# Attention's probabilities times values: whole fp32 products on four 32-column tiles in place of products of split parts

## The chip, the cores and the metric

One core of one Trainium2 chip runs the kernel. The metric is the time of one execution on the device, in microseconds. Three runs before the change took 622.23, 622.97 and 624.82 us, median 622.97.

## The reference

A block of a gated cross-attention model: two batches of 1024 queries of 256 numbers attend to a context of 154 rows with 16 heads of 16 numbers; then every token passes one shared and two of eight routed feed-forward networks.

```python
qp = (q @ Wq.T + bq).reshape(b, t_q, h, d // h).transpose(0, 2, 1, 3)
kp = (k @ Wk.T + bk).reshape(b, t_kv, h, d // h).transpose(0, 2, 1, 3)
vp = (v @ Wv.T + bv).reshape(b, t_kv, h, d // h).transpose(0, 2, 1, 3)
scores = jnp.einsum('bhqd,bhkd->bhqk', qp, kp) / jnp.sqrt(jnp.float32(d))
scores = jnp.where(mask, -jnp.inf, scores)
attn = jax.nn.softmax(scores, axis=-1)
out = jnp.einsum('bhqk,bhkd->bhqd', attn, vp)
...
x = x + jnp.tanh(g_xattn[0]) * attention(_layernorm(x), ctx_1024, ctx_1024, mask, ...)
x = x + jnp.tanh(g_ffn[0]) * mixture_of_experts(_layernorm(x), ...)
```

The change concerns one line of it, `attn` times `vp`.

## The kernel before

The kernel is written in plain Bass: each engine has its own program (`@block.sync` for the DMA queue, `gpsimd`, `tensor`, `scalar`, `vector`), each is worked off in the order in which it is written, and semaphores tie them together. There is no scheduler. Where an operand must be exact to fp32, it is split into a high part (rounded to the type fp32r) and a low part (the rest, by a subtraction on VectorE), and a product becomes three fp32r matmuls: high by high, high by low, low by high.

The attention stage goes over 8 groups of 256 queries (4 for each batch). A group has 12 units: two halves of 8 heads (`hf`), two tiles of 128 queries (`j`), and 3, 3 and 2 heads at a time. For a unit `u`, TensorE (PE) computes the scores of its heads into one of three PSUM banks (`scores`, lines 705 to 708: three products and the mask), VectorE (DVE) takes their maxima (line 1151), and ScalarE (ACT) writes the exponentials to `prob` with the sums (line 954). The probabilities of a half lie behind one another: 8 heads by 154 keys are 1232 columns, cut into 10 chunks of 128 (the last has 80), so a chunk holds pieces of one or two heads. Three units behind, in unit `u`, PE turns the chunks that belong to unit `u - 3` (`turn`, line 721; 4, 4 and 2 chunks) into the banks `turned`; ACT copies them to `pt_hi` (`turned_hi`, line 966), and one unit later DVE writes the rest to `pt_lo` (`turned_lo`, line 1160). The semaphore `t_hi` goes from ACT to DVE, `t_free` from DVE back to PE.

The values are not stored per head but as "blocks": a table of 1280 rows (key positions of the eight heads behind one another) by 128 columns (8 heads of 16 numbers), zero except where a row's head meets its own columns. SyncE (SP) writes zeros over a DRAM table, then the values at their places, then loads it to `vs`; this is done for high and low parts, for two batches and two halves. So one matmul of a chunk, 128 rows by 128 columns of `vs` against 256 columns of `pt`, adds that chunk to all eight heads' outputs; most of its weights are zeros. `pv` issues them: three for each of the 10 chunks, 30 for each half of a group, into `products_pv`. For the first half they stand in three pieces: chunks 0 to 3 at the end of the group, 4 to 6 behind unit 0 of the next group and 7 to 9 behind unit 2 (`PV_FIRST`); for the second half behind units 6, 7 and 8 of the next group (`PV_SECOND`).

Around them PE also does, in every group: the turned and normalized queries and their product with Wq for the next group (behind unit 6, and ahead of unit 11, line 665), the turned output of the group before (behind unit 10, needing ACT's copy `ot` in unit 9), and for the router the turned `y2` (behind unit 1) and its logits (behind unit 3, line 756). All of these go through one bank, `misc`, passed around by `m_free`.

In the first group DVE also adds the bias to the values (`v_f` and `vr_f`), ACT makes `v_hi` and `vr_hi`, and DVE `v_lo` and `vr_lo` (`work_ahead`), which SP waits for. After the attention stage, the feed-forward networks take the rest of the time; the change doesn't touch them.

## Time and profile before

| what | value |
| --- | --- |
| runs, median (lowest to highest) | 622.97 us (622.23 to 624.82) |
| the profiled execution's own time | 620.35 us |
| its span, first to last instruction | 618.6 us |
| its mean granted TensorE clock | 0.986 |
| busy share of PE, DVE, ACT | 94%, 84%, 64% |
| the attention stage | from about 21 to about 230 us |

Engines are PE (matmul), PEld (weight load, beside PE), DVE (VectorE), ACT (ScalarE), POOL (GpSimd) and SP (SyncE). A timeline's row has start, duration, engine, line, operation, output and inputs, the shape of the weights (rows*columns of the array) and of the moving operand, and in brackets how long the engine had been idle and what it waited for. A PE matmul's duration includes the way through the array, which overlaps with the next one's: the pace is seen from one start to the next. The granted clock is 1.00 at 2.4 GHz.

### The profile page before, as it was taken

To read this page: it belongs to the slowest core of one execution; us is meant where nothing else is said; L and a number is where in the kernel's file an instruction comes from. 1 tells how busy PE (TensorE), PEld (TensorE's weight loads), DVE (VectorE), ACT (ScalarE), POOL (GpSimd) and SP (SyncE) were. 2 spreads that over 40 slices of the span, in tenths; PEclk is the share of its full clock that TensorE was granted. 3 is DMA by queue.
4 is the path that set the end of the run, shared out by engine and by line. 5 is a ranking of instruction groups with operands and counts; after the bars stand their busy time and mean duration, and the time that the engine had idled before them with its cause. 6 is when DMAs were issued, how large, how long until landed. Compare 5 with 4: busy or idle time off the path is not lost.

```text
span 618.6 us, 14341 instructions
## 1 busy us (share of the span) xinstructions
PE 582.5 (94%) x4621; PEld 563.5 (91%) x4621; DVE 521.4 (84%) x1160; ACT 396.5 (64%) x1177; POOL 157.7 (25%) x186
## 2 busy tenths in 40 slices
PE   5788999999999988899999999999999999999994
PEld 4578898998988988899999999999999999999993
DVE  3787888788889779894999899899899899899688
ACT  2577787877878874222776776676677677677240
POOL 2211000000000001200344445445455455352100
PEclk9969999999999999899999999999999999999998
DMA  8896000037000111026365666775775775771362
GB/s 230 251 251 167 31 19 19 1 102 226 12 17 1 35 34 36 19 69 221 108 235 201 228 239 195 230 251 173 240 242 182 241 247 178 220 240 35 119 213 94
DMA packets 81116, 90.53 MB, mean 146 GB/s; under 512 B 15353, under 2 KB 72057, under 8 KB 80953
## 3 DMA queue, kind: packets, MB, share of 16 engines
q1 hardware_dynamic: 76665, 79.86, 40.2%
q0 software_dynamic: 4416, 10.24, 5.6%
q8 instruction: 18, 0.29, 0.2%
q14 instruction: 17, 0.14, 0.1%
HBM read 75.81 MB, written 16.10 MB: 149 GB/s over the span
## 4 chain that ended last, share of the span: by engine, by line
PE 56%; issue 31%; DVE 8%; POOL 1%; SPq 1%; DMA 1%; ACT 1%; POOLq 0%; ACTq 0%; DVEq 0%
PE scores L844 19%; PE products_pv L858 14%; PE turned L858 14%; PE turned L844 6%; PE turned L830 2%; DVE X L1544 1%; DMA mask_i<-in_mask_BxSxS_ik_dram 1%; DVE ht_lo L1344 1%; DVE pj_lo L1323 1%; POOL kb L575 1%; PE misc L906 1%; DVE negmax L1151 0%; ACT kb L943 0%; DVE ht_hi L1338 0%; DVE X L1355 0%
## 5 line engine op out<-in xcount | busy, mean ns | idle before, releaser
L954 ACT ACTIVATE prob<-scores,negmax 128x154 f32<-128x154 f32 x256 | 97.5, 394 | 42.4 <-DVE negmax L1151 36.0
L1054 ACT ACTIVATE h_f<-scores,b_now 128x256 f32<-128x256 f32 x186 | 78.2, 472 | 59.5 <-PE scores L844 39.8
L982 ACT ACTIVATE pj_hi<-raw_pj 128x512 fp32r<-128x512 f32 x100 | 60.2, 628 | 68.9 <-PE turned L858 68.9
L844 PE MATMUL scores<-rows_turned_hi,fc_hi 128*128 128x256 f32 x372 | 104.0, 279 | 0.0
L844 PE MATMUL scores<-rows_turned_hi,fc_lo 128*128 128x256 f32 x372 | 103.6, 279 | 0.0
L844 PE MATMUL scores<-rows_turned_lo,fc_hi 128*128 128x256 f32 x372 | 103.6, 278 | 0.0
L1344 DVE TENSOR_TENSOR ht_lo<-h_f,ht_hi 128x512 fp32r<-128x512 f32 x124 | 85.7, 691 | 3.4
L858 PE MATMUL products_pv<-pj_hi,ht_hi 128*128 128x256 f32 x248 | 73.5, 296 | 2.9 <-DVE ht_lo L1344 2.5
L600 POOL DMA_INDIRECT rows<-x_rows,src_row x46 | 48.3, 1051 | 88.1 <-issue 47.4
L858 PE MATMUL products_pv<-pj_lo,ht_hi 128*128 128x256 f32 x248 | 70.6, 284 | 0.0
L858 PE MATMUL products_pv<-pj_hi,ht_lo 128*128 128x256 f32 x248 | 70.5, 284 | 0.0
L844 PEld LDWEIGHTS scores<-rows_turned_hi,fc_hi 128*128 128x128 f32 x372 | 70.5, 190 | 0.0
L858 PE MATMUL turned<-pj_hi,ht_hi 128*128 128x256 f32 x248 | 70.0, 282 | 0.0
L858 PE MATMUL turned<-pj_lo,ht_hi 128*128 128x256 f32 x248 | 70.0, 282 | 0.0
L858 PE MATMUL turned<-pj_hi,ht_lo 128*128 128x256 f32 x248 | 69.9, 282 | 0.0
L844 PEld LDWEIGHTS scores<-rows_turned_lo,fc_hi 128*128 128x128 f32 x372 | 69.9, 188 | 0.0
L844 PEld LDWEIGHTS scores<-rows_turned_hi,fc_lo 128*128 128x128 f32 x372 | 69.8, 188 | 0.0
L1151 DVE TENSOR_REDUCE negmax<-scores 128x3 f32<-128x462 f32 (+1 forms) x96 | 55.5, 579 | 16.9 <-PE scores L708 16.2
L1338 DVE CAST ht_hi<-h_f 128x512 fp32r<-128x512 f32 x124 | 55.3, 446 | 14.8 <-ACT h_f L1054 14.0
L1198 DVE TENSOR_TENSOR fc_lo<-raw_fc,fc_hi 128x512 fp32r<-128x512 f32 x100 | 66.2, 682 | 0.9
L1323 DVE TENSOR_TENSOR pj_lo<-raw_pj,pj_hi 128x512 fp32r<-128x512 f32 x100 | 66.6, 688 | 0.1
L567 POOL TENSOR_TENSOR rstd<-veps,neg_half 128x2 f32<-128x2 f32 x16 | 11.2, 703 | 210.4 <-DVE veps L1118 210.4
(197 smaller groups left out, 1726.1 us busy)
## 6 DMA issues: line engine op xcount, KB each, us to landing
raw_pj<-in_L_ffn_Wproj_dram SPq DMA_DIRECT2D x46, 512.0 KB, 5.0
raw_fc<-in_L_ffn_Wfc_dram SPq DMA_DIRECT2D x23, 1024.0 KB, 5.0
v_blocks_hi<-zeros SPq DMA_DIRECT2D x4, 640.0 KB, 7.3
v_blocks_lo<-zeros SPq DMA_DIRECT2D x4, 640.0 KB, 7.8
vs_hi<-v_blocks_hi SPq DMA_DIRECT2D x4, 640.0 KB, 4.8
vs_lo<-v_blocks_lo SPq DMA_DIRECT2D x4, 640.0 KB, 6.6
z_of_choice<-z_rows SPq DMA_DIRECT2D x4, 640.0 KB, 7.1
X<-in_x_dram SPq DMA_DIRECT2D x8, 256.0 KB, 5.4
```

The lines of the kernel that those rows point to most:

```text
L600: nc.gpsimd.indirect_dma_start(out=xr[:, i, :], out_offset=None, in_=x_rows, in_offset=bass.IndirectOffsetOnAxis(ap=src_row[:, BT * t + i: ...
L830: last = nc.tensor.transpose(x_bank[:, (k * BT + i) * P:(k * BT + i + 1) * P], xr[:, i, k * P:(k + 1) * P], ident[:, :])
L844: last = mm(h_bank[p][:, c * BN:(c + 1) * BN], w[:, k, hid], xx[:, k, :], start=k == 0 and i == 0, stop=k == KC - 1 and i == 2)
L858: last = mm(y_bank[i][:, 0:D], h[:, c, i * P:(i + 1) * P], w[slot][:, c, :], start=c == 0 and j == 0, stop=c == HC - 1 and j == 2)
L954: last = A(prob[:, n, h * KV:(h + 1) * KV], s_bank[u % S_BANKS][:, (h - h0) * KV:(h - h0 + 1) * KV], ACT.Exp, bias=negmax[:, par, j, hf, h ...
L982: A(pj_hi[slot][:, 2 * p:2 * p + 2, :], raw_pj[slot][:, 2 * p:2 * p + 2, :], ACT.Copy).then_inc(pj_his, 1)
L1054: last = A(h_f[:, p, c, :], h_bank[p][:, c * BN:(c + 1) * BN], ACT.Gelu_apprx_tanh, bias=b1_now[:, par, 2 * p + c:2 * p + c + 1])
L1151: V.tensor_reduce(negmax[:, par, j, hf, h0:h0 + nh], s_bank[u % S_BANKS][:, 0:nh * KV].rearrange("p (h k) -> p h k", k=KV), axis=AX.X, op= ...
L1198: V.tensor_tensor(fc_lo[:, :, cols], raw_fc[slot][:, :, cols], fc_hi[:, :, cols].bitcast(FP32), ALU.subtract)\
L1323: V.tensor_tensor(pj_lo[slot][:, chunks, :], raw_pj[slot][:, chunks, :], pj_hi[slot][:, chunks, :].bitcast(FP32), ALU.subtract)\
L1338: V.tensor_copy(ht_hi[:, pair, :], h_f[:, p]).then_inc(dv, 1)
L1344: V.tensor_tensor(ht_lo[:, pair, :], h_f[:, p], ht_hi[:, pair, :].bitcast(FP32), ALU.subtract).then_inc(h_ready, 1)
```

## The change

Probabilities and values are no longer split. `pt` and `vs` are whole fp32, and a matmul of whole fp32 takes the place of three. Only the columns of the heads that a chunk holds are used: the 128 columns of the blocks are cut into four tiles of 32 (a pair of heads each), and `PV_ROUNDS` lists for each half 13 products (tile, chunk), in rounds of four with four different tiles; tile 2 has four products, the others three. A product has weights of 32 columns and writes 32 partitions of `products_pv`.

The products of a half stand in one piece: the first half's at the end of the group, behind unit 11, the second half's behind unit 5 of the next group. Of the turned chunks, ACT copies those of the banks 0 and 2, DVE those of bank 1 (the middle four chunks); the semaphore `t_hi` is gone and `t_free` is one for each bank. `v_hi`, `vr_hi`, `v_lo` and `vr_lo`, the tables of low parts, their zeros, writes and loads are gone.

```diff
-PV_FIRST = {0: (4, 7), 2: (7, 10)}
-PV_SECOND = {6: (0, 4), 7: (4, 7), 8: (7, 10)}
+PV_ROUNDS = [[(0, 0), (1, 2), (2, 4), (3, 7)], [(0, 1), (1, 3), (2, 5), (3, 8)], [(0, 2), (1, 4), (2, 6), (3, 9)], [(2, 7)]]
+PV_PARTS = [sum(p == t for r in PV_ROUNDS for p, _ in r) for t in range(4)]
+PV_FIRST, PV_SECOND = 11, 5
+DVE_BANK = 1
...
-        vx = [nc.dram_tensor(f"v_blocks_{n}", [B, HALVES, NCH * P, P], FP32, kind="Internal").ap() for n in ("hi", "lo")]
+        vx = nc.dram_tensor("v_blocks", [B, HALVES, NCH * P, P], FP32, kind="Internal").ap()
...
-            def pv(hf, c0, c1):
-
-                for c in range(c0, c1):
-                    r = CHROWS[c]
-                    for i, (v, p) in enumerate(((vs[0], pt_hi), (vs[1], pt_hi), (vs[0], pt_lo))):
-                        last = mm(pv_bank[:, hf * GN:(hf + 1) * GN], v[0:r, hf, c, :], p[0:r, hf, c, :],
-                                  start=c == 0 and i == 0, stop=c == NCH - 1 and i == 2)
-                if c1 == NCH:
-                    last.then_inc(pv_done, 1)
-
-            def pv_inputs(b, hf, turned):
-
-                pe.wait_ge(ld_v[hf], b * 32 + 32)
-                pe.wait_ge(t_free, turned + T_BANKS)
+            def pv_inputs(b, hf, steps):
+
+                pe.wait_ge(ld_v[hf], b * 16 + 16)
+
+                for i in range(T_BANKS):
+                    pe.wait_ge(t_free[i], steps + 1)
+
+            def pv(hf):
+
+                seen = [0] * len(PV_PARTS)
+                for r in PV_ROUNDS:
+                    for t, c in r:
+                        k = CHROWS[c]
+                        last = mm(pv_bank[t * 32:(t + 1) * 32, hf * GN:(hf + 1) * GN], vs[0:k, hf, c, t * 32:(t + 1) * 32], pt[0:k, hf, c, :],
+                                  start=seen[t] == 0, stop=seen[t] == PV_PARTS[t] - 1)
+                        seen[t] += 1
+                last.then_inc(pv_done, 1)
...
-                    if u in PV_FIRST and before:
-                        pv(0, *PV_FIRST[u])
-                    if u in PV_SECOND and before:
-                        if PV_SECOND[u][0] == 0:
-                            pv_inputs(b_before, 1, g * UNITS)
-                        pv(1, *PV_SECOND[u])
+                    if u == PV_SECOND and before:
+                        pv_inputs(b_before, 1, g * STEPS)
+                        pv(1)
...
-                pe.wait_ge(ot_done, g + 1)
-                pv_inputs(b, 0, g * UNITS + UNITS // 2)
-                pv(0, 0, PV_FIRST[0][0])
+                    if u == PV_FIRST:
+                        pe.wait_ge(ot_done, g + 1)
+                        pv_inputs(b, 0, g * STEPS + STEPS // 2)
+                        pv(0)
...
-            def turned_lo(g, v):
+            def turned(g, v):
                 n, i, hf, j = unit(v)
+                if i != DVE_BANK:
+                    return
                 c0, m = CHUNKS[i]
-                dve.wait_ge(t_hi, g * UNITS + v + 1)
-                for r, a, z in rows(c0, m):
-                    cols = slice(j * P, (j + 1) * P)
-                    last = V.tensor_tensor(pt_lo[0:r, hf, a:z, cols],
-                                           t_bank[v % T_BANKS][0:r, (a - c0) * P:(z - c0) * P].rearrange("p (c q) -> p c q", q=P),
-                                           pt_hi[0:r, hf, a:z, cols].bitcast(FP32), ALU.subtract)
-                last.then_inc(t_free, 1)
+                if j == 0:
+
+                    dve.wait_ge(pv_done, g * 2 + hf + 1)
+                dve.wait_ge(t_full, g * UNITS + v + 1 + UNITS - NB + 1)
+                V.tensor_copy(pt[:, hf, c0:c0 + m, j * P:(j + 1) * P],
+                              t_bank[v % T_BANKS][:, 0:m * P].rearrange("p (c q) -> p c q", q=P)).then_inc(t_free[i], 1)
```

On ACT `turned_hi` becomes `turned`, which skips bank 1 and writes `pt`; the tail of the stage calls `pv(1)` once, and no `pv(0)`.

How the order moves, first on PE, from the last unit of the first group into the next one. Before, the products of a chunk (`products_pv`, three each) stand around the next group's first scores:

```order
L708 MATMUL scores<-mask_big,ident_r 128x308
L721 MATMUL turned<-ident,prob 128x128
L721 MATMUL turned<-ident,prob 80x128
L730 MATMUL products_pv<-pt_hi,vs_hi 128x256
L730 MATMUL products_pv<-pt_hi,vs_lo 128x256
L730 MATMUL products_pv<-pt_lo,vs_hi 128x256
...
L705 MATMUL scores<-kb,q_hi 128x462
...
L708 MATMUL scores<-mask_big,ident_r 128x462
L730 MATMUL products_pv<-pt_hi,vs_hi 128x256
L730 MATMUL products_pv<-pt_hi,vs_lo 128x256
L730 MATMUL products_pv<-pt_lo,vs_hi 128x256
...
L721 MATMUL turned<-ident,prob 128x128 x4
```

After the change the thirteen products of the half stand in one row, ahead of those scores:

```order
L700 MATMUL scores<-mask_big,ident_r 128x308
L713 MATMUL turned<-ident,prob 128x128
L713 MATMUL turned<-ident,prob 80x128
L730 MATMUL products_pv<-pt,vs 32x256 x13
L697 MATMUL scores<-kb,q_hi 128x462
...
L700 MATMUL scores<-mask_big,ident_r 128x462
L713 MATMUL turned<-ident,prob 128x128 x4
```

The piece that stood behind the next group's scores has moved ahead of them, and the turned probabilities follow the scores directly.

Then DVE, in the second unit of the first group, where it prepares the values. Before (`v_f`, `vr_f` are the values, `negmax` the maxima of a unit):

```order
L1282 TENSOR_TENSOR v_f<-turned,bv_row 128x256 x2
L1282 TENSOR_TENSOR vr_f<-turned,bv_row 26x256 x2
L1151 TENSOR_REDUCE negmax<-scores 128x3
L1287 TENSOR_TENSOR v_lo<-v_f,v_hi 128x512
L1287 TENSOR_TENSOR vr_lo<-vr_f,vr_hi 26x512
L1288 CAST wr_parts<-wr_raw 128x2x8
L1289 TENSOR_TENSOR wr_parts<-wr_raw,wr_parts 128x2x8
L1151 TENSOR_REDUCE negmax<-scores 128x2
```

After:

```order
L1267 TENSOR_TENSOR v_f<-turned,bv_row 128x256 x2
L1267 TENSOR_TENSOR vr_f<-turned,bv_row 26x256 x2
L1135 TENSOR_REDUCE negmax<-scores 128x3
L1270 CAST wr_parts<-wr_raw 128x2x8
L1271 TENSOR_TENSOR wr_parts<-wr_raw,wr_parts 128x2x8
L1135 TENSOR_REDUCE negmax<-scores 128x2
```

The two subtractions between the second and the third unit's maxima are gone; the casts of the router's weights stay.

On ACT at the same place, before (`prob` are the exponentials):

```order
L943 ACTIVATE kb<-k_lo,head_rows 128x154 x8
L954 ACTIVATE prob,psums<-scores,negmax 128x154 x6
L989 ACTIVATE v_hi<-v_f 128x512
L989 ACTIVATE vr_hi<-vr_f 26x512
L954 ACTIVATE prob,psums<-scores,negmax 128x154 x5
L966 ACTIVATE pt_hi<-turned 128x4x128
L954 ACTIVATE prob,psums<-scores,negmax 128x154 x3
L966 ACTIVATE pt_hi<-turned 128x4x128
```

After:

```order
L934 ACTIVATE kb<-k_lo,head_rows 128x154 x8
L945 ACTIVATE prob,psums<-scores,negmax 128x154 x11
L959 ACTIVATE pt<-turned 128x4x128
L945 ACTIVATE prob,psums<-scores,negmax 128x154 x5
L959 ACTIVATE pt<-turned 128x128
L959 ACTIVATE pt<-turned 80x128
```

The two copies behind the first six exponentials are gone, and so is the split of bank 1's chunks, which DVE takes.

## Rows read from the trace of the kernel before

**Rows 1.** The page, part 1, engine PE: busy us, share of the span, instructions.

```profile
PE 582.5 (94%) x4621; PEld 563.5 (91%) x4621; DVE 521.4 (84%) x1160; ACT 396.5 (64%) x1177; POOL 157.7 (25%) x186
```

**Rows 2.** Stretches: length, each engine's busy us (instructions), granted clock, DMA share, GB/s.

```profile
20.90:45.27 24.37, 17.83 (x88) 14.94 (x89) 19.71 (x42) 15.14 (x66) 3.67 (x3) 0.79 0.84 220
69.70:197.01 127.31, 123.18 (x901) 115.62 (x901) 107.30 (x290) 102.60 (x430) 6.93 (x10) 1.00 0.16 48
```

**Rows 3.** Timeline of PE, starts of the q product: start, us, engine, line.

```profile
69.70 0.39 PE L665 MATMUL misc<-rows_turned_hi,wq_hi 128*128 128x256 f32 x1 [0.46 <-DVE att L1179]
197.01 0.39 PE L665 MATMUL misc<-rows_turned_hi,wq_hi 128*128 128x256 f32 x1 [0.44 <-DVE att L1179]
```

**Rows 4.** Timeline of PE, twelve products of one piece, first one and what follows.

```profile
110.34 0.28 PE L730 MATMUL products_pv<-pt_hi,vs_hi 128*128 128x256 f32 x1
111.76 0.49 PE L656 MATMUL misc<-ident,rows 128*128 128x128 f32 x3
```

**Rows 5.** Line 688: its answer (ns min/median/max), its narrow shape (mean ns), its timeline.

```profile
L688 PEld LDWEIGHTS turned<-wv_t,ctx_t x16: 101/146/190, 16.7 to 19.9; 128*128 128x128 f32 x8, 128*26 128x26 f32 x8
L688 PE MATMUL turned<-wv_t,ctx_t x16: 379/379/483, 16.7 to 20.1; 128*128 128x256 f32 x8, 128*26 128x256 f32 x8
...
L688 PE MATMUL turned<-wv_t,ctx_t 128*26 128x256 f32 x8 | 1.9, 381 | 0.0
...
16.67 1.99 PE L688 MATMUL turned<-wv_t,ctx_t 128*128 128x256 f32 x8
18.59 1.91 PE L688 MATMUL turned<-wv_t,ctx_t 128*26 128x256 f32 x8
20.43 0.28 PE L693 MATMUL products_pv<-ident,b_rows 72*128 72x72 f32 x1
```

**Rows 6.** Timelines of PE, VectorE and ScalarE in one even group, around misc's uses.

```profile
102.49 0.33 PE L656 MATMUL misc<-ident,y 128*128 128x128 f32 x1 [0.29 <-DVE y L1123]
105.07 0.69 DVE L1130 TENSOR_TENSOR y2t_lo<-misc,y2t_hi 128x512 fp32r<-128x512 f32 x1 [0.41 <-ACT y2t_hi L932]
106.12 0.17 PE L756 MATMUL misc<-wr_parts,y2t_hi 128*128 128x16 f32 x1
117.47 0.62 ACT L973 ACTIVATE ot<-products_pv 128x512 f32<-128x512 f32 x1
118.97 0.60 PE L746 MATMUL misc<-ident,ot 128*128 128x128 f32 x4
```

**Rows 7.** Groups of one shape on VectorE: busy us, mean ns, idle before.

```profile
L1160 DVE TENSOR_TENSOR pt_lo<-turned,pt_hi 128x512 fp32r<-128x512 f32 x8 | 5.5, 684 | 0.1
...
L1262 DVE COPY ctx_t<-turned 128x308 f32<-128x308 f32 x1 | 0.5, 467 | 0.0
```

**Rows 8.** Timelines of VectorE and of ScalarE, first group, units 1 and 2.

```profile
23.93 0.62 DVE L1151 TENSOR_REDUCE negmax<-scores 128x3 f32<-128x462 f32 x1
26.36 0.69 DVE L1287 TENSOR_TENSOR v_lo<-v_f,v_hi 128x512 fp32r<-128x512 f32 x1 [1.81 <-ACT v_hi L989]
27.86 0.47 DVE L1151 TENSOR_REDUCE negmax<-scores 128x2 f32<-128x308 f32 x1
...
25.70 0.63 ACT L989 ACTIVATE v_hi<-v_f 128x512 fp32r<-128x512 f32 x1
28.36 0.39 ACT L954 ACTIVATE prob<-scores,negmax 128x154 f32<-128x154 f32 x1 [1.53 <-DVE negmax L1151]
```

**Rows 9.** Timeline of PE, end of the first group.

```profile
45.98 0.36 PE L730 MATMUL products_pv<-pt_hi,vs_hi 128*128 128x256 f32 x1
48.99 0.47 PE L705 MATMUL scores<-kb,q_hi 128*128 128x462 f32 x1 [1.35 <-DVE q_lo L1135]
```

**Rows 10.** Timelines of PE and VectorE, end of the attention stage.

```profile
227.63 0.41 PE L721 MATMUL turned<-ident,prob 128*128 128x128 f32 x2 [1.03 <-DVE pt_lo L1160]
229.17 0.30 PE L830 MATMUL turned<-ident,rows 128*128 128x128 f32 x1 [0.70 <-issue]
...
227.00 2.07 DVE L1160 TENSOR_TENSOR pt_lo<-turned,pt_hi 128x128 fp32r<-128x128 f32 x6
```

More of the change, by code:

```diff
@@ L170, in tmp @@
             return early.enter_context(nc.sbuf_tensor(name, shape, dt))
-        v_hi = tmp("v_hi", [P, B, D], FP32R)
-        v_lo = tmp("v_lo", [P, B, D], FP32R)
-        vr_hi = tmp("vr_hi", [KVR, B, D], FP32R)
-        vr_lo = tmp("vr_lo", [KVR, B, D], FP32R)
         v_f = tmp("v_f", [P, B, D])
@@ L291, in build @@
         t_full = sem("t_full")
-        t_hi = sem("t_hi")
-        t_free = sem("t_free")
+        t_free = [sem(f"t_free_{i}") for i in range(T_BANKS)]
         pv_done = sem("pv_done")
@@ L397, in zero_v @@
                 def zero_v(b):
[L398 to L401 removed]
+                    for h in range(HALVES):
+                        sp.dma_start(vx[b, h].rearrange("(p c a) f -> p c (a f)", p=P, a=D // P),
+                                     zeros[:, :].unsqueeze(1).to_broadcast([P, NCH * P // D, D])).then_inc(vx_zero[b], 16)
                 def blocks_of_v(b):
[L405 to L410 removed]
+                    sp.wait_ge(vx_zero[b], 16 * HALVES)
+                    for hf in range(HALVES):
+                        for src, r0, n in ((v_f, 0, P), (vr_f, P, KVR)):
+                            dst = bass.AP(vx.tensor, vx[b, hf].offset + r0 * P, [[P, n], [KV * P + HD, HH], [1, HD]])
+                            sp.dma_start(dst, src[:, b, hf * P:(hf + 1) * P].rearrange("p (h f) -> p h f", h=HH)).then_inc(vx_in[b], 16)
                     sp.wait_ge(vx_in[b], VX_WRITES)
@@ L982, in pj_high @@
                 A(pj_hi[slot][:, 2 * p:2 * p + 2, :], raw_pj[slot][:, 2 * p:2 * p + 2, :], ACT.Copy).then_inc(pj_his, 1)
-            def work_ahead(u):
-                if u == 1:
-                    for i, (f, h) in enumerate(((v_f, v_hi), (vr_f, vr_hi))):
-                        act.wait_ge(v_added, i + 1)
-                        A(h[:, :, :], f[:, :, :], ACT.Copy).then_inc(v_hi_ready, 1)
             def body(g, par, before, more, shared_fc=False):
@@ L1014, in body @@
                         base += 1
-                    if not before:
-                        work_ahead(u)
                     if u >= LATE_T or before:
-                        turned_hi(g, u - LATE_T)
+                        turned(g, u - LATE_T)
             for i, w in ((1, wk_t), (2, wv_t)):
@@ L1076, in _ @@
             for u in range(LATE_T):
-                turned_hi(GROUPS, u - LATE_T)
+                turned(GROUPS, u - LATE_T)
             hi_of(y2t_hi[:, :, :], M_ALL - 5)
@@ L1284, in work_ahead @@
                 if u == 1:
-                    for i, (f, h, l) in enumerate(((v_f, v_hi, v_lo), (vr_f, vr_hi, vr_lo))):
-                        dve.wait_ge(v_hi_ready, i + 1)
-                        V.tensor_tensor(l[:, :, :], f[:, :, :], h[:, :, :].bitcast(FP32), ALU.subtract).then_inc(v_ready, 1)
                     link(V.tensor_copy(wr_parts[:, :, 0, :], wr_raw[:, :, :]))
```

47 lines of the change are left out of this document (17 added, 30 removed).

## The prediction

> **What bounds the kernel now.** Read the page's first part, then a table of stretches, then TensorE's timeline. PE is busy 94% of the span [rows 1]. The change lies in the attention stage, which ends near 230 us. In its even part, 69.70 to 197.01, PE is busy 123.18 of 127.31 us at a granted clock of 1.00, VectorE 107.30 and ScalarE 102.60 [rows 2]: PE sets the pace, the others have a sixth and a fifth of slack. Its q product starts at 69.70 and, five groups on, at 197.01 [rows 3], so a group of 256 queries takes 25.46 us. The reader is to see in [rows 4] what probabilities times values cost in it: twelve matmuls from 110.34 to the next work at 111.76, 0.118 us each. (Durations overlap; starts are what counts.) Thirty in each half group make 3.55 us, 16 halves 56.8 us, all on PE's path. At the stage's start it is otherwise: from 20.90 to 45.27 PE is busy 17.83 of 24.37 us, at a mean clock of 0.79 [rows 2], and the chain runs through VectorE.
>
> **The products.** Removed per half: 30 matmuls of split parts, 3.55 us. Added: 13 products, one for each chunk and the pairs of heads that it touches, on four tiles of 32 columns. The trace has whole-fp32 products in line 688, eight of them, recorded as 16 instructions: a whole product is two matmuls with two weight loads. Half of those have 26 columns of weights, and stand for a 32-column tile [rows 5]: eight instructions take 1.91 us, of which the last's own duration is 0.38, so (1.91 - 0.38)/7 = 0.219 us from start to start, no less than with 128 columns. A narrow product alone is not cheaper: 2 x 0.22 = 0.44 us. What decides is how much of a product lies beside the next one, on another tile. No row of before has two tiles at work. The bounds: nothing overlaps, 13 x 0.44 = 5.7 us; or all of a round of four, so that tile 2 with its four products ends last, 4 x 0.44 = 1.76 us. In between: matmuls start in program order, as in every row of the timeline, and the program puts both matmuls of a product one behind the other. The second must wait for its own tile; the first of the next tile can start beside it, but not before it. That is 0.22 us per product, 13 x 0.22 + 0.22 = 3.08 us. I take this.
>
> To it come the changes of shape. From 16.67 to 18.59 eight instructions at 0.219 and the first weights (0.483 - 0.379 = 0.10, the longest less the shortest) leave 0.07 us; from 18.59 to 20.43, leaving the narrow shape, 1.84 - 1.75 = 0.09 [rows 5]. Both together I take at 0.2 per half. The Trainium skill, "TensorEngine Tiling (Array Packing)", section Key Properties, has a change of tiling mode drain TensorE; a full drain by the gap between duration and pace in these rows would be 0.38 - 0.22 = 0.16 us, 0.32 for both, and the sum would be 2 us longer; the trace shows about half.
>
> The first weights of the next tile may show too: nothing (hidden), 0.016 us (the narrow shape's first load, 8 x (0.381 - 0.379)), or the shortest load's whole 0.101 us [rows 5]. I take 0.01, between the first two, since the narrow rows themselves show almost none. 3.08 + 0.2 + 0.13 = 3.4 us per half, 0.15 less than now: **-2.4 us** in 16 halves (-4.3 to 0 for loads of nothing to 0.02).
>
> **What the lumps uncover.** Today's products stand in six pieces, behind units 11, 0, 2, 6, 7 and 8; then they stand in two, behind 11 and 5. The pieces covered waits. The router's matmuls at 106.12 need y2t_lo, ready at 105.07 + 0.69 = 105.76 [rows 6]: slack 0.36, and nine matmuls (1.06 us) go from ahead of them, so up to 0.7 us of wait. The turned outputs at 118.97 need ScalarE's copy, ready at 117.47 + 0.62 = 118.09 [rows 6]: slack 0.88, and the two pieces of 1.06 us behind units 7 and 8 go; but ScalarE, with less to copy, comes earlier too, and I put 0.2 us (between 0 and 1.24). The other way, the 0.29 us that PE waits for y [rows 6] goes, since the lump of 3.4 replaces 21 matmuls (2.48 us) there. Net 0.4 us a group, seven groups: **+2.8 us** (0 to 7).
>
> **VectorE and ScalarE** lose, per group, four 512-column copies on ScalarE and on VectorE all subtractions (eight of 0.684 and eight short ones); VectorE gains four copies of 128x512, between 0.467 (a copy of 308 columns) and 0.684 [rows 7]. Both engines are hidden in the even part, so I count it at nothing there; it keeps them from binding if PE gets faster.
>
> At the start they are the path. VectorE finishes the second unit's maxima at 23.93 + 0.62, waits 1.81 us for v_hi, subtracts, and only at 27.86 takes the third unit's maxima; ScalarE makes v_hi and vr_hi from 25.70 and waits 1.53 us for these maxima until 28.36 [rows 8]. All of it goes, and two small casts (0.3 us) remain. ScalarE's next exponentials are then held by its own exponentials of the unit before, which end where v_hi starts, 25.70: 28.36 - 25.70 = 2.66. **-2.7 us** (0, if something else holds the first group, to -6.4: a mean clock of 0.79 is 42% of the stretch at the lower level, 1.2 GHz, instead of 2.4; of PE's 17.83 busy us 7.5 would fall there, and half of these, 3.7 us, is the most that a clock that stays up gives back).
>
> At the end of the first group PE waits 1.35 us for q_lo, after twelve product matmuls (1.4 us) [rows 9]. There the lump has 3.4: the wait is covered, **-1.2 us** (0 to -1.35).
>
> At the stage's end PE waits 1.03 us for pt_lo and then 0.70 for all of it, six subtractions of 2.07 us in a row on VectorE [rows 10]. Copies split over two engines take their place: **-1.5 us** (-0.5 to -1.7); VectorE's long chain behind it starts that much earlier.
>
> The value blocks move half the bytes through SyncE's queue, with fewer writes and no zeros for low parts. The first products at 45.98 don't wait for them today, so this is worth nothing; with v ready earlier nothing queued behind is later.
>
> **The sum.** -2.4 + 2.8 - 2.7 - 1.2 - 1.5 = -5.0 us against the profiled execution's own 620.35: 615.35. The median of the runs shown is 622.97, 2.6 above, so I predict 618.0. The forecast's own range, with the bounds of its terms, is 610 to 625.
>
> **Rivals.**
> 1. All four tiles run at once; a product's second matmul doesn't hold the others back. A half is 1.76 + 0.2 = 1.95 us, 1.6 less; 16 halves -25.6. The outside terms give -5.4, the shorter lumps uncover 2.8 and about 3 more, as ScalarE's slack shrinks: -25 us, 598. For it: the rounds name four different tiles, and nothing but order ties them. Against: the adjacent pair. 
> 2. Slower: tiles take turns, each product waiting for the one before. Place: the 16 lumps; price 13 x 0.44 + 0.2 = 5.9 us, 2.35 more than 3.55; 16 x 2.35 = 37.6, less 5.4, plus 2.8, then less some 2 as longer lumps cover more: +33, 656. It decides from the pace at which a half costs 0.16 more than now: (3.71 - 0.42)/13 = 0.253 us per product, not far above my 0.23. For it: every whole product in the trace goes this way, if on one tile. Chance 0.14.
> 3. Tiles overlap, but each new tile's weights are loaded in the open: 0.101 more per product [rows 5], 13 x 0.101 = 1.31 a half less the 0.13 counted, 16 x 1.18 = 18.9 us: 637. Against it stands that loads are hidden in the narrow rows. Chance 0.08.
>
> **From this the numbers.** My forecast 0.50, other causes 0.04. About 0.5% is what a measurement here tells from no change: 619.9 to 626.1. Of the forecast's chance two thirds lie below, a quarter within. Faster: 0.33 + 0.24 = 0.57; same: 0.12 + 0.02 = 0.14; slower: 0.14 + 0.08 + 0.05 + 0.02 = 0.29. The range 592 to 638 takes in the first and third rival and leaves out the second and edges.
>
> **What would show it.** In the timeline, 26 matmuls of 32 columns a half: first matmuls of neighbouring products 0.22 us apart (mine), nearly together in a round (rival 1), or 0.44 apart (rival 2). Between the turned probabilities and the next scores, 3.4, 1.95 or 5.9 us. The q product's starts 25.5, 23.1 or 30 us apart. v_lo's wait gone and the third unit's exponentials near 25.7. Waits of PE before the router's matmuls where there are none now. I am wrong if the group's period leaves 24.9 to 26.2 us, or if the first group's gain is taken back before the first products.

## The result, and the profile after

The changed kernel takes 605.28 us (605.03 to 607.49), the kernel before, on the same chip, 623.75 us: a ratio of 0.971 with an interval of 0.968 to 0.975. It is faster by 18.5 us, where 5.0 was predicted; the time lies inside the range on record, and below the forecast's own range of 610 to 625. The profiled execution of the changed kernel is its slowest, 607.49 us, and that of the kernel before, 620.35 us, lies under all its timed runs. So the two traces differ by 12.9 us only: 14.8 us less from the first scores (20.90 and 22.72) to those of the last unit (221.13 and 208.18), nothing behind them, and 1.8 us more ahead of the first ones. The other twelve traces have their first scores at 21.7 to 23.4 us, the one with the old products too, so I don't put the 1.8 us down to the change. What the rest of the 18.5 us is, no trace here shows.

The page's first part, engine PE, which answers to [rows 1]; then the five steady groups, the stretch from the first scores to the second q product, and the end of attention (length, busy time and instructions of PE, PEld, DVE, ACT and POOL, granted clock, DMA share, GB/s). The first of these answers to [rows 2]. The first stretch of [rows 2] ends 1.5 us later than the second q product, at 45.27; the row of before with the same ends as the changed kernel's is the last one here:

```profile
PE 565.1 (93%) x4557; PEld 521.0 (86%) x4557; DVE 488.8 (81%) x1062; ACT 379.3 (63%) x1143; POOL 157.3 (26%) x186
```

```profile
64.18:185.32 121.14, 111.02 (x860) 87.07 (x860) 87.23 (x230) 93.20 (x410) 7.29 (x10) 1.00 0.12 40
22.72:42.03 19.31, 14.67 (x77) 12.14 (x78) 15.54 (x34) 11.52 (x55) 3.26 (x3) 0.91 0.53 146
208.18:214.23 6.05, 4.78 (x49) 3.16 (x48) 4.79 (x14) 4.06 (x19) 0.69 (x1) 1.00 0.01 1
```

```profile
20.90:43.78 22.88, 16.34 (x77) 13.45 (x77) 18.23 (x40) 13.65 (x60) 3.67 (x3) 0.78 0.82 210
```

PE's idle time in five steady groups has grown from 4.1 us (127.31 - 123.18) to 10.1 us (121.14 - 111.02). The period fell from 25.46 us to 121.14 / 5 = 24.23 us. That is less than the products alone should give. The timeline of PE around one half, which answers to [rows 4], first cut off 0.1 us after the half's start and then whole:

```profile
102.21 0.42 PE L730 MATMUL products_pv<-pt,vs 128*32 128x256 f32 x4
...
102.21 1.93 PE L730 MATMUL products_pv<-pt,vs 128*32 128x256 f32 x26
104.06 0.44 PE L713 MATMUL turned<-ident,prob 128*128 128x128 f32 x2
```

A half takes 104.06 - 102.21 = 1.85 us, against 3.55, from its first start to the next work's. Its first start also comes later than before: 0.20 us behind the last turned chunk, where it was 0.03, and 0.23 us behind the mask's product, where it was 0.14. So entering the narrow shape costs 0.17 and 0.09 us that the 1.85 doesn't hold. In its first 0.1 us four matmuls start. The trace has all 26 starts, in us after the first: 0, 0.007, 0.013, 0.020; then 0.240 to 0.260; 0.456 to 0.476; and so on by 0.216, six times four and two single ones. Four tiles work at once, two matmuls for each product: the first rival's mechanism.

So 1.70 us is saved in each half by its own length, 3.4 in each group, and 3.2 when the two entries are counted; the period gives only 1.23 of it, and 2.0 us go to waits and to starting again behind them. The timeline of one group shows the waits (in brackets: idle before, and what ended it), to be held beside those of [rows 3, 6]. Here `y` is y2, the normalized rows for the router, `y2t_lo` the low part of its turned copy, `ot` ScalarE's copy of a finished group's output, and `att` VectorE's work on that output when it is turned, which leaves the bank `misc` to the q product:

```profile
112.58 0.39 PE L657 MATMUL misc<-rows_turned_hi,wq_hi 128*128 128x256 f32 x1 [0.35 <-DVE att L1164]
114.98 1.93 PE L730 MATMUL products_pv<-pt,vs 128*32 128x256 f32 x26
120.01 0.65 PE L648 MATMUL misc<-ident,y 128*128 128x128 f32 x4 [0.78 <-DVE y L1107]
123.40 0.28 PE L751 MATMUL misc<-wr_parts,y2t_hi 128*128 128x16 f32 x1 [0.66 <-DVE y2t_lo L1114]
126.75 1.93 PE L730 MATMUL products_pv<-pt,vs 128*32 128x256 f32 x26
135.68 0.65 PE L741 MATMUL misc<-ident,ot 128*128 128x128 f32 x4 [0.53 <-ACT ot L966]
137.12 0.39 PE L657 MATMUL misc<-rows_turned_hi,wq_hi 128*128 128x256 f32 x1 [0.35 <-DVE att L1164]
```

Before, PE waited for att (0.46) and y (0.29); the router's products and the turned outputs waited for nothing. Now y2t_lo and ot end waits as well, and y's is longer. In the five groups together PE waits 3.7 us for y, 2.6 for ot, 2.0 for y2t_lo (the 0.66 shown is the longest, the others are 0.29 to 0.45) and 1.8 for att.

The first group: VectorE, ScalarE's third unit, and PE's wait for q_lo, answering to [rows 8, 9]:

```profile
25.72 0.62 DVE L1135 TENSOR_REDUCE negmax<-scores 128x3 f32<-128x462 f32 x1
26.55 0.47 DVE L1135 TENSOR_REDUCE negmax<-scores 128x2 f32<-128x308 f32 x1
...
27.48 0.39 ACT L945 ACTIVATE prob<-scores,negmax 128x154 f32<-128x154 f32 x1
...
46.51 0.48 PE L697 MATMUL scores<-kb,q_hi 128*128 128x462 f32 x1 [0.17 <-DVE q_lo L1119]
```

From the first scores the third unit's exponentials start after 27.48 - 22.72 = 4.76 us, before after 28.36 - 20.91 = 7.45: 2.69 less. The wait for q_lo fell from 1.35 to 0.17.

The end, answering to [rows 10], and what follows it:

```profile
214.23 0.63 PE L823 MATMUL turned<-ident,rows 128*128 128x128 f32 x4
...
227.46 1.11 PE L648 MATMUL misc<-ident,y 128*128 128x128 f32 x4 [3.31 <-DVE y L1107]
```

From the last unit's scores to the first turn of the shared blocks it is 6.05 us instead of 8.04. Of these 2.0 us the half of products that stands there gives 1.6; the waits of 1.03 and 0.70 us are gone, but one of 1.17 us for a y stands in their place. 13 us later PE waits 3.31 us for the last group's y2, where it waited 1.64 us before, and still has it 2.0 us earlier (19.28 us behind the last unit's scores instead of 21.28). The gain goes behind it: in the 3.31 us of waiting the granted clock falls (0.80 in their mean), and stays at 0.50, 1.2 GHz, for the next 5.4 us. The wait before, and the stretches from the turn of y2 to the products on `both`, the choices of experts (before, then after):

```profile
242.41 0.66 PE L656 MATMUL misc<-ident,y 128*128 128x128 f32 x4 [1.64 <-DVE y L1123]
```

```profile
242.41:250.24 7.83, 7.58 (x60) 7.24 (x61) 6.55 (x21) 1.09 (x2) 1.60 (x1) 1.00 0.21 67
227.46:237.05 9.59, 9.59 (x61) 9.59 (x61) 6.55 (x21) 1.09 (x2) 1.60 (x1) 0.71 0.17 58
```

The same work takes 1.76 us more, at a clock of 0.71 instead of 1.00. In the seven traces below that have such a wait there (3.1 to 3.3 us) it takes 8.5 to 9.7 us. From the last unit's scores to the end both kernels take 397.5 us: in this execution the end gave nothing. Four of the runs below leave the end as it is (the pairs, the values' split put back, the router later, the statistics earlier); there the same way is 0.4 to 1.4 us shorter than before.

### The profile page after: what moved, and what is told of

Its sections match the earlier page's. It is cut to its first block, busy times and chain, and to the rows that moved or that the text cites. A ratio compares the mean times of both kernels' runs of the same rounds, so it can differ in the third digit from the quotient of the medians.

```text
span 605.7 us, 14079 instructions
## 1 busy us (share of the span) xinstructions
PE 565.1 (93%) x4557; PEld 521.0 (86%) x4557; DVE 488.8 (81%) x1062; ACT 379.3 (63%) x1143; POOL 157.3 (26%) x186
## 4 chain that ended last, share of the span: by engine, by line
PE 60%; issue 29%; DVE 8%; POOL 1%; DMA 1%; ACT 0%; SPq 0%; POOLq 0%; ACTq 0%; DVEq 0%
PE scores L837 19%; PE products_pv L851 14%; PE turned L851 14%; PE turned L837 6%; PE turned L823 2%; DVE X L1526 1%; DMA w<-in_L_xattn_Wv_dram 1%; DVE ht_lo L1326 1%; DVE pj_lo L1305 1%; POOL kb L567 1%; PE turned L680 1%; PE misc L897 1%; PE misc L648 0%; PE scores L634 0%; DVE negmax L1135 0%
```

## The experiments

Two theories on the small period: **P**, the halves' new places took away cover from chains on VectorE and ScalarE; **W**, any faster PE would meet such waits. On the array there were **A** (each tile runs for itself) and **B** (the prediction's staircase).

**Order of the products.** All products of a tile in one run:

```diff
-PV_ROUNDS = [[(0, 0), (1, 2), (2, 4), (3, 7)], [(0, 1), (1, 3), ...
+PV_ROUNDS = [[(0, 0), (0, 1), (0, 2)], [(1, 2), (1, 3), (1, 4)], [(2, 4), ...
```

> The same 13 whole products in each half, but all products of one tile one after the other: tile 0's three, tile 1's three, tile 2's four, tile 3's three. In the changed kernel the 26 matmuls of a half start in groups of four and the half takes 1.85 us. Theory A (each tile takes its matmuls in order from what has been handed to it, and a long line for one tile does not hold the next tile back): the half stays near 1.9 us and the time near 605 us. Theory B (a matmul can start beside its neighbour in the program, but what stands behind a matmul that waits for its own tile waits too): only the three places where the tile changes give an overlap, so (26 - 3) x 0.216 = 5.0 us for a half, 3.1 us more, and between 4 and 6.3 us more for a group's period; 637 to 652 us. In between (a limited number of matmuls is looked past): a half of 3 to 4.5 us.

Two products of a tile in a row:

```diff
+PV_ROUNDS = [[(0, 0), (0, 1), (1, 2), (1, 3), (2, 4), (2, 5), (3, 7), (3, 8)], ...
```

> The same products, two of one tile next to each other before the next tile comes (four matmuls of a tile in a row; first tiles 0 to 3 with two products each, then the rest). Theory A: a half near 1.9 us as before. Theory B: the tile changes 7 times, so (26 - 7) x 0.216 = 4.1 us for a half and some 625 to 640 us. If TensorE looks past two waiting matmuls but not past four or more, this kernel is slowed and the changed kernel, with two matmuls of a tile in a row, is not: a half of 2.5 to 3.5 us.

PE's timeline, one half of each (runs, then pairs):

```profile
95.79 3.30 PE L730 MATMUL products_pv<-pt,vs 128*32 128x256 f32 x26
99.03 0.47 PE L697 MATMUL scores<-kb,q_hi 128*128 x1
```

```profile
103.06 1.94 PE L730 MATMUL products_pv<-pt,vs 128*32 128x256 f32 x26
104.93 0.44 PE L713 MATMUL turned<-ident,prob 128*128 128x128 f32 x2
```

Pairs: 1.87 us a half, 607.3 us, as in the changed kernel. Runs: 3.24 us, 623.9 us, the whole gain gone (one time each). B is refuted, and A holds with a limit. In the pairs, four matmuls start within 0.040 us, though the program has four of the first tile ahead of the second's: three of them wait and are passed. In the runs, with six of the first tile in a row, the starts are 0, 0.240, 0.455, 0.461, 0.671, 0.701. The fourth is the second tile's first (a tile's first matmul is recorded with 0.40 us, the others with 0.38), and it comes only when the first tile's third has started and three wait behind it. It is the same at the other two changes of tile: the third tile's first comes 0.006 us behind the second's third of six, the fourth's 0.006 us behind the third's fifth of eight. Three waiting matmuls of a tile are passed, four are not.

The pairs show one thing more. The program's last matmul of a half, on tile 3, carries the semaphore that the half is done. It starts 0.19 and 0.40 us ahead of two matmuls of tile 2 that stand before it in the program. Still the semaphore rises only 0.43 us behind its recorded end, 0.03 behind the end of the later of the two, in all sixteen halves (0.015 behind its own end in the changed kernel, where it also starts last). Starts pass one another; this semaphore kept the program's order.

**No tiles, and twice the tiles.**

```diff
-                for r in PV_ROUNDS: ...
+                for c in range(NCH):
+                    last = mm(pv_bank[:, ...], vs[0:k, hf, c, :], pt[0:k, hf, c, :], start=c == 0, stop=c == NCH - 1)
```

> Whole fp32 products and no tiles: ten products of 128 columns in each half, each two matmuls. Everything else as in the changed kernel. By the pace of a whole product on the full array (0.219 for a matmul of 26 columns is the floor of rows seen; 0.216 for 256 columns in the tiles) a half is 20 x 0.216 = 4.3 us, 2.45 us more than with tiles and 0.75 more than the split products of before. Theory (what PV frees is mostly taken back by waits, 0.36 us of the period for each us of PV as long as the waits last, 2.1 us for a group, and all of it beyond): period 24.2 + 4.9 - 2.1 = 27 us, 605 + 8 x 2.8 = 628 us. Rival (every us of PV counts whole): 24.2 + 4.9 = 29.1 us, 644 us. If dropping the low parts were the whole gain and the tiles nothing: 605 us.

```diff
+                for again in range(2):
+                    seen = [0] * len(PV_PARTS)
                     for r in PV_ROUNDS: ...
```

> Each half's 26 matmuls issued twice (the second time starts the sums afresh, so the result is the same): 1.75 us more for a half, 3.5 us more for a group, at the same places. Theory (the waits behind the lumps, y, y2t_lo, ot and att, are chains on VectorE and ScalarE that run on while PE works, so they take up what PE gains and give back what it loses): the period goes from 24.2 back to about 25.5 us, the waits shrink by about 2 us for a group, 605 + 10 to 12 = 615 to 617 us. Rival (the four waits come from the places where the halves now stand, and not from PE being faster): they stay, and the whole 3.5 us counts: 27.7 us, 605 + 8 x 3.5 = 633 us.

Full width: 638.18 us, ratio to before 1.023 (1.020 to 1.026); a half takes 4.13 us from start to start, the period is 28.5 us. Without tiles whole products lose: dropping the low parts was not the gain. Issued twice: 629.78 us (1.0105, 1.0073 to 1.0137), period 27.4 us. Its waits:

```profile
130.89 0.65 PE L648 MATMUL misc<-ident,y 128*128 128x128 f32 x4 [0.17 <-DVE y L1108]
134.29 0.28 PE L752 MATMUL misc<-wr_parts,y2t_hi 128*128 128x16 f32 x1 [0.68 <-DVE y2t_lo L1115]
148.30 0.65 PE L742 MATMUL misc<-ident,ot 128*128 128x128 f32 x4 [0.51 <-ACT ot L967]
```

Only the wait for y shrank (in five groups from 3.7 to 0.7 us), because the half behind unit 11 stands right ahead of it. The others did not: ot stays at 2.6, att goes from 1.8 to 2.2, y2t_lo from 2.0 to 3.5, and 3.1 of the 3.5 us added to a group count. For these three W falls: a PE with more to do in the new places meets them all the same.

**Place and products apart.**

```diff
-PV_FIRST = {0: (4, 7), 2: (7, 10)}
-PV_SECOND = {6: (0, 4), 7: (4, 7), 8: (7, 10)}
+PV_SECOND = {5: (0, NCH)}
...
-                pv(0, 0, PV_FIRST[0][0])
+                pv(0, 0, NCH)
```

> The kernel before with its split products (30 for a half, 0.118 us each), but each half in one piece where the changed kernel has it: the first half behind unit 11, the second behind unit 5. Theory P (the four waits of the changed kernel come from the places: the pieces of PV at units 0, 2 and 6 to 8 used to stand between the engines that make y, y2t_lo, ot and att and the PE work that waits for them): the waits appear here too, 1.5 to 2.1 us for a group, and the period goes from 25.46 to about 27.2 us: 623 + 8 x 1.7 = 637 us. Theory W (the waits come from PE being faster): no product is faster here, so the waits stay small and the time is 621 to 625 us.

635.33 us, ratio 1.0178 (1.0154 to 1.0203): slower by 11.9 us, with every product as before. The period is 137.94 / 5 = 27.59 us, 2.13 more:

```profile
136.24 0.65 PE L655 MATMUL misc<-ident,y 128*128 128x128 f32 x4 [0.17 <-DVE y L1118]
139.63 0.28 PE L755 MATMUL misc<-wr_parts,y2t_hi 128*128 128x16 f32 x1 [0.68 <-DVE y2t_lo L1125]
151.95 0.63 PE L720 MATMUL turned<-ident,prob 128*128 128x128 f32 x4 [0.46 <-DVE pt_lo L1155]
154.00 0.65 PE L745 MATMUL misc<-ident,ot 128*128 128x128 f32 x4 [0.57 <-ACT ot L968]
155.52 0.38 PE L664 MATMUL misc<-rows_turned_hi,wq_hi 128*128 128x256 f32 x1 [0.43 <-DVE att L1174]
```

The waits for y2t_lo and ot are here with the old products: for these two P is shown. The rest of the change then takes the period from 27.59 to 24.23. That these 3.36 us are so near the products' 3.2 to 3.4 is a net of several: the wait for pt_lo, 0.46 us a group, goes with the low parts, the one for y grows by 0.6, the one for y2t_lo shrinks by 0.3. The other way round, the new products in the old places:

```diff
-PV_FIRST, PV_SECOND = 11, 5
+PV_FIRST = {0: (1,), 2: (2, 3)}
+PV_SECOND = {6: (0,), 7: (1,), 8: (2, 3)}
```

> The changed kernel with each half cut into three pieces at the units of before (first half: one round of four products behind unit 11, one in unit 0, the rest in unit 2; second half: units 6, 7 and 8). Four pieces more for a group, each with a change of the array's shape at both ends, about 0.1 us each by the changed kernel's rows: 0.8 us more PE for a group. Theory P: the waits for y, y2t_lo, ot and att shrink by 1.5 to 2 us for a group, so the net is 0.8 to 1.3 us less: 595 to 599 us. Theory W: nothing comes back and the extra changes of shape cost 6 us: 611 us.

```profile
119.81 0.47 PE L698 MATMUL scores<-kb,q_hi 128*128 x1 [0.33 <-DVE q_lo L1125]
120.84 0.64 PE L731 MATMUL products_pv<-pt,vs 128*32 128x256 f32 x8
121.41 0.66 PE L714 MATMUL turned<-ident,prob 128*128 128x128 f32 x4
...
123.87 0.65 PE L649 MATMUL misc<-ident,y 128*128 128x128 f32 x4 [0.95 <-DVE y L1113]
```

611.05 us (0.9795, 0.9772 to 0.9818): W's number. The waits for y2t_lo and ot are gone, as P says. But two rounds cost 0.57 us (120.84 to 121.41) where their steps take 2 x 0.216; the six pieces are 4.3 us for a group against 3.7; and the first half's remnant behind unit 11 no longer covers q_lo (0.33) and y (0.95). The steady periods are 24.4 to 24.6 us. The pieces cover too little now that they are short, and that is W: at the old places a faster PE meets waits too, others than in the new ones. The stretches of five steady groups, the old products in the new places and then the new products in the old ones, complete a table:

```profile
72.57:210.51 137.94, 126.32 (x900) 113.73 (x900) 106.50 (x290) 102.15 (x430) 6.92 (x10) 1.00 0.15 45
67.50:189.79 122.29, 113.80 (x861) 84.91 (x861) 87.85 (x230) 92.98 (x409) 7.29 (x10) 1.00 0.12 40
```

| products, places | period, us | PE idle in a group, us |
| --- | --- | --- |
| old, old (before) | 25.46 | 0.83 |
| old, new | 27.59 | 2.32 |
| new, old | 24.46 | 1.70 |
| new, new (the changed kernel) | 24.23 | 2.02 |

With the old products the new places cost 2.13 us of period, with the new ones they gain 0.23: two pieces in a group in place of six have fewer changes of shape, and PE is busy 0.56 us less (22.20 against 22.76). Both steps raise the waits, and they don't add: P and W both hold, each for other waits.

**The start.**

```diff
+                    for i, (f, h) in enumerate(((v_f, v_hi), (vr_f, vr_hi))):
+                        act.wait_ge(v_added, i + 1)
+                        A(h[:, :, :], f[:, :, :], ACT.Copy).then_inc(v_hi_ready, 1)
...
+                        V.tensor_tensor(l[:, :, :], f[:, :, :], h[:, :, :].bitcast(FP32), ALU.subtract)
```

> The changed kernel with the split of the values put back at the start, though nothing uses it: ScalarE copies v_hi and vr_hi at unit 1 of the first group, VectorE waits for them and subtracts v_lo and vr_lo. Stores and loads stay as in the changed kernel (one copy of the values). The prediction put 2.7 us on this term. If it is right: the stretch from the first scores to the second q product, 19.3 us in the changed kernel against 22.9 before, goes back up by 2.4 to 3 us, and the time to about 608 us. Rival: the first stretch is shorter because of the smaller number of stores, or because a half of PV stands in the wait for q_lo: 605 us, and the stretch stays near 19.3 us.

609.35 us (0.9769, 0.9746 to 0.9792), 4.1 us more than the changed kernel (3.4 by the two ratios). VectorE's wait is back (timeline), and the first stretch is 23.19 us (the table of stretches):

```profile
27.14 0.69 DVE L1285 TENSOR_TENSOR v_lo<-v_f,v_hi 128x512 fp32r<-128x512 f32 x1 [1.81 <-ACT v_hi L988]
```

```profile
21.68:44.87 23.19, 16.67 (x76) 13.76 (x77) 17.25 (x36) 13.16 (x59) 3.66 (x3) 0.78 0.64 167
```

That is 3.9 us longer than the changed kernel's 19.31, more than the 2.7 of the chain: the granted clock of the stretch is 0.78 here, 0.78 before and 0.91 in the changed kernel. PE idles longer behind VectorE, and more of its work falls at the lower level, 1.2 GHz. Stores, loads and q_lo are excluded as the cause. All traces agree: the three with this split of the values take 22.7 to 23.2 us at 0.77 to 0.78, the eleven without it 18.8 to 20.2, nine of them at 0.91, two at 0.83. What the clock is worth alone is seen in two runs below that have the same program there: 20.22 us at 0.83 (all three moves) and 18.97 at 0.91 (with the search moved too).

**The chains, one by one.** The copy ot and what follows one unit earlier, with y1's split:

```diff
-                    if u == 9 and before:
+                    if u == 8 and before:
                         out_copied(g)
...
-                    if u == 10 and before:
+                    if u == 9 and before:
                         out_turned(g, base)
```

> The changed kernel, with the chain from the second half to the X of the group one unit earlier (ScalarE's copy ot before unit 8's exponentials instead of 9's, PE's turn of it and VectorE's att in unit 9 instead of 10), and y1's split before it on ScalarE (unit 6) and VectorE (unit 7), since both use the misc bank. Theory P: the second half is done at unit 5, so the waits for ot (0.52, with 0.17 of switching) and att (0.35 and 0.27) are there only because their producers' places fitted a half that ended at unit 8; both go, 0.9 to 1.3 us for a group with no other wait in their place: 605 - 7 x 1.1 = 597 us. Rival (the misc bank is what is scarce: y1's parts keep it until then): PE waits for y1t_lo instead and the time stays at 603 to 606 us.

606.39 us (0.9724, 0.9700 to 0.9747): the rival's number. Not y1t_lo but the same ot ends the wait, longer, since ScalarE still has unit 7's exponentials ahead of the copy; att's wait is gone and y's has grown:

```profile
118.61 0.65 PE L648 MATMUL misc<-ident,y 128*128 128x128 f32 x4 [1.24 <-DVE y L1107]
...
133.18 0.65 PE L741 MATMUL misc<-ident,ot 128*128 128x128 f32 x4 [0.89 <-ACT ot L966]
```

y2's turn, split and router one unit later:

```diff
-                    if u == 1 and before == 2:
+                    if u == 2 and before == 2:
                         pe.wait_ge(y2_ready, g - 1)
...
-                    if u == 3 and before == 2:
+                    if u == 4 and before == 2:
                         router_logits(base + 1)
```

> The changed kernel, with y2's turn in unit 2 instead of 1, its split behind the exponentials of unit 2 and the maxima of unit 3, and the router's products in unit 4 instead of 3. Theory P: VectorE has y2 ready about a unit (1.2 us) ahead of PE, the waits for y (0.76) and y2t_lo (0.67) go in the six groups that have a router: 605 - 6 x 1.4 = 597 us. Rival: the chain only moves; y1's turn in unit 6 then waits for the logits in the misc bank, or the split waits behind the exponentials as before: 601 to 605 us.

604.19 us (0.9689, 0.9662 to 0.9717). y's wait is gone, y2t_lo's is 0.38 in this group (2.5 us in five, where it was 2.0), and a turn now waits for exponentials: the rival's second half.

```profile
121.65 0.65 PE L713 MATMUL turned<-ident,prob 128*128 128x128 f32 x4 [0.54 <-ACT prob L945]
123.54 0.28 PE L751 MATMUL misc<-wr_parts,y2t_hi 128*128 128x16 f32 x1 [0.38 <-DVE y2t_lo L1114]
```

The statistics of the finished group into VectorE's wait for q_hi:

```diff
                         group_out(g - 1, base)
+                    if u == 10 and before:
+                        norm_stats(tiles_of(g - 1))
...
-                    if u == 11 and before:
-                        norm_stats(tiles_of(g - 1))
```

> The changed kernel with VectorE's statistics of the finished group (two of L1096 with what follows, some 1.25 us) directly behind att and X in unit 10, where VectorE then waits 1.74 us for q_hi, in place of behind unit 11's copy of pt. If the chain X, statistics, y2 holds the period (Theory P: the halves' new places took away its cover), y2 is ready 1.2 us earlier, PE's wait for y (0.78) goes in six groups: 605 - 5 = 600 us. If PE just meets the next wait (y2t_lo, ot or att grow by as much): 604 to 606 us.

604.84 us (0.9689, 0.9665 to 0.9714). y comes down to 0.17, y2t_lo is 3.5 us in five groups instead of 2.0, 0.68 in the one shown; period 23.9. Each chain alone gives next to nothing: PE just meets the next one.

```profile
118.80 0.66 PE L648 MATMUL misc<-ident,y 128*128 128x128 f32 x4 [0.17 <-DVE y L1107]
122.21 0.28 PE L751 MATMUL misc<-wr_parts,y2t_hi 128*128 128x16 f32 x1 [0.68 <-DVE y2t_lo L1114]
```

**All of them.** The statistics, the router in unit 4, ot ahead of unit 6's exponentials (ScalarE waits there), its turn and att in unit 9, y1's split in units 6 and 7:

```diff
-                    if u == 9 and before:
+                    if u == 6 and before:
                         out_copied(g)
...
-                    if u == 3 and before == 2:
+                    if u == 4 and before == 2:
                         router_logits(base + 1)
```

> Three moves in the changed kernel together: the statistics behind att as in the run with the statistics alone; the router's products in unit 4 in place of 3 (y2's turn stays in unit 1); ScalarE's copy ot before the exponentials of unit 6, where ScalarE waits over 1 us for VectorE, in place of unit 9's, with PE's turn of it and att in unit 9 and y1's split one unit earlier. Each takes one of the four waits (y 0.78, y2t_lo 0.66, ot 0.53 with 0.17 of switching, att 0.35): 2.3 us for a group. Theory P with PE as the only bound: 605 - 6.5 x 2.3 = 590 us, period 21.9 us. If the circle of scores, maxima, exponentials and turns (three score banks) holds PE as well: the period stays above 23 us and PE waits for exponentials in place of the four: 596 to 602 us.

592.94 us, ratio 0.9497 (0.9472 to 0.9522). The stretch of five steady groups, and all that PE still waits for in one:

```profile
63.65:174.37 110.72, 108.05 (x864) 87.79 (x862) 86.61 (x230) 92.41 (x412) 7.29 (x10) 1.00 0.13 44
```

```profile
114.73 0.65 PE L648 MATMUL misc<-ident,y 128*128 128x128 f32 x4 [0.17 <-DVE y L1107]
...
127.75 0.66 PE L741 MATMUL misc<-ident,ot 128*128 128x128 f32 x4 [0.30 <-DVE rows_turned_lo L1114]
```

The period is 22.14 us, 2.09 less than the changed kernel's, and PE idles 0.53 us in a group, less than before the change. The second theory of the expectation, that the circle of scores and exponentials holds PE above 23 us, is refuted. At the end of attention, with the search for experts moved behind y2:

```diff
-            dve.wait_ge(m_free, M_ALL - 2)
-            best(0, TILES - GT)
             group_out(GROUPS - 1, M_ALL - 3)
...
             split_x(1)
+            dve.wait_ge(m_free, M_ALL - 2)
+            best(0, TILES - GT)
```

> The three moves, and at the end of attention VectorE's search for the best experts of the first seven groups (3.0 us, 219.8 to 222.8 in the changed kernel) behind the last group's att, X, statistics and y2 in place of ahead of them. In the changed kernel PE waits 3.31 us for that y2. If that wait is where the end gave its gain back: 3 us less than the three moves alone. Rival: the routing that follows (choices, places) then comes as late as before and PE's wait of 2.51 us for ht_lo at 246 us grows instead: no difference.

```profile
211.62 0.65 PE L648 MATMUL misc<-ident,y 128*128 128x128 f32 x4 [1.55 <-DVE y L1107]
221.30 0.49 PE L882 MATMUL misc<-both,before_p 128*128 128x128 f32 x2 [1.69 <-DVE both L1390]
```

590.87 us, ratio 0.947 (0.945 to 0.949), 2.1 us less than the three moves alone. The wait for y fell from 3.30 to 1.55, and 1.69 us for the choices appeared where the three moves had none. In the two traces only 1.1 us of the gain lies behind the last unit's scores; 1.2 us lies in the first stretch, which is the same program in both (18.97 us at 0.91 against 20.22 at 0.83). So the move of the search is worth about 1 us by the traces. It is the fastest version here, 33 us under the kernel before.

## Why the prediction was wrong

**The step that failed** is the one on the products: "matmuls start in program order ... the first of the next tile can start beside it, but not before it. That is 0.22 us per product, 13 x 0.22 + 0.22 = 3.08 us."
**Mis-sized, in the other direction**: the waits that the lumps uncover, +2.8 us with an upper bound of 7. The old products in the new places cost 11.9 us, 2.13 for a group instead of 0.4; in the changed kernel itself, 3.2 saved less the 1.23 that the period gives, it is 2.0. The router's wait is 0.4 us a group in the mean, and in one of five at its bound (0.66 of "up to 0.7"). ot's is 0.52, not 0.2: ScalarE's lighter load did not bring the copy earlier, since it stands behind exponentials that wait for VectorE's maxima (1.13 us at 130.65) and then leave ScalarE no gap up to the copy at 134.94. y's was to go, and with halves of 3.5 us it nearly does (0.17), but not with halves of 1.85. And a wait costs more than the bracket shows: the last product of the scores ahead of ot starts at 134.78 and streams for 0.21 us, so PE's pace breaks off for 0.69 us where the bracket, which counts from the end of the recorded duration of 0.37, says 0.53.

**The steady group in one line**: 25.46 before, + 2.13 for the places with the old products = 27.59, - 3.36 for the rest of the change = 24.23, - 2.09 for the three moves = 22.14, 3.32 us under before, where the products alone save 3.2 and PE's idle time went from 0.83 to 0.53. In the other order the first two steps are - 1.00 and - 0.23.

**Right**: VectorE's path at the start (2.69 of 2.7) and q_lo's wait (1.18 of 1.2); the clock had only a place in that term's bound. The other 1.2 us of the 3.9 I put down to it: two runs with the same program in that stretch, at 0.83 and 0.91, lie 1.25 us apart. In the five steady groups PE waits for no copy of the turned probabilities, as forecast. **Off by its whole size in the profiled execution**: the end's -1.5; the waits that were to go made room for another, and what the faster halves gained there, 2.0 us up to the turn of y2, the lower clock behind the wait of 3.31 us took back but for 0.2.

**The sum by what was measured**: -27.2 + 11.9 - 4.1 + 0 = -19.4 against 18.5. With -26 for the products and 3.4 for the start it is -17.5. It is a check and no proof, as the steps don't add in every order. That the forecast is only 13.5 us off is luck: the products gave some 24 us more than I said and the waits took 9 more, and the time lies in the range only because the range was drawn to take in the first rival. That rival had the right half (1.95 us) and a time 7 us too low: it put 5.8 us on the waits.

## What to carry to other kernels

When an operation becomes faster and is moved in one change, price the two apart: run the old operation in the new place, and the new one in the old place, since the two prices need not add. Products on several column tiles of the array overlap if few matmuls of one tile stand in a row (two and four did here, six did not), so deal them out in rounds. Where several chains each hold the engine for some tenths of a microsecond, moving one shows next to nothing; move all before judging. And where a gain is gone, look at the granted clock behind the wait, not only at the wait.

## What was not expected of the hardware

- Whole fp32 products on four 32-column tiles: four matmuls start within 0.02 us, rounds are 0.216 us apart, the pace of one matmul alone [rows 5]. Three waiting matmuls of a tile were passed, with six in a row they were not (3.24 against 1.87 us a half). The semaphore on the program's last matmul rose only when the two that it had passed were done (0.43 us behind its own end).
- A half's changes of shape: 1.85 - 8 x 0.216 = 0.12 us inside the half, and 0.09 to 0.17 us ahead of its first start, 0.2 to 0.3 together, where 0.2 was taken.
- Leaving out 1.8 us of VectorE's wait in the first group raised the granted clock of that stretch from 0.78 to 0.91 (3.9 us in all, 1.2 beyond the chain itself).
- A wait of PE of 3.31 us at the end of attention cost 1.76 us more behind it: the clock was at 0.50 for 5.4 us. Before, and in the run with the search moved, waits of 1.64 and 1.55 us at the same place left it at 1.00.
- VectorE's plain fp32 copy of 128x512 out of a bank takes 0.68 us, as long as the subtraction that it replaced [rows 7], not nearer 0.467.
